# Expert layers of a hybrid block: tokens sorted without padding, (tile, expert) pairs instead of padded tiles

### What is the reference?

```
logits = xt @ Wg                       # 4096 tokens, 8 experts
probs = jax.nn.softmax(logits, axis=-1)
pT = probs.T
_, top_idx = jax.lax.top_k(pT, cap)    # cap = 512: each expert takes its 512 likeliest tokens
sel = zeros((E, T), bool).at[arange(E)[:, None], top_idx].set(True)
masked = jnp.where(sel, pT, -jnp.inf)
assigned = sel.any(axis=0)
tok2exp = jnp.where(assigned, jnp.argmax(masked, axis=0), jnp.argmax(pT, axis=0))
weights = jnp.take_along_axis(probs, tok2exp[:, None], axis=1)[:, 0]
for e in range(E):
    gate = jnp.where(tok2exp == e, weights, 0.0)
    h = jax.nn.gelu(xt @ W1[e], approximate=False) @ W2[e]     # 128 -> 256 -> 128
    out = out + gate[:, None] * h
```

### What was edited?

The sorted list has no padding any more: the part of an expert starts where that of the one before ends, so the 4096 tokens fill 32 tiles exactly, and 32 tiles per layer are gathered and transposed, in 11 turns. A tile can hold tokens of several experts, so the products run over 39 pairs (tile, expert): pair k belongs to the expert e for which it is due and to tile k - e, and its result is stored as tile k of `routed_out`. The transposed tiles are kept in SBUF (`sorted_xT`, 46 places, of which 7 lie ahead of tile 0), and the first product takes its tile through a register as well as the weights. There are still 13 turns of three pairs; the last two gather nothing. The one-hot tables are 32 instead of 39 columns wide; the starts are a plain running sum; the pair table is computed ahead of `source` instead of behind it. The weights are loaded by 16 DMAs, in reversed order of experts, where three loaded them before, and TensorE's register load now stands ahead of the first products of a turn, where it stood ahead of the second.

```diff
@@ -54,7 +54,8 @@
     F = W1.shape[2]
     FC = F // P
     CAP = max(1, T // E)
-    RT = (T + E * (P - 1)) // P
+    RT = NT + E - 1
+    TURNS = -(-NT // 3)
     DI, TAPS = w_conv.shape
     NB = DI // P
     N = A_log.shape[1]
...
@@ -112,7 +113,7 @@
         early = r_delta[:, 1, :]
         mask, qk_s, ov_s = early[:, 0:S], early[:, S:S + D], early[:, S + D:S + 2 * D]
         wconv_row = early[0:1, 512:512 + TAPS * DI].rearrange("p (k c) -> p k c", k=TAPS)
-        kcmp = early[:, 1536:1536 + RT * E].rearrange("p (k e) -> p k e", e=E)
+        kcmp = early[:, 1536:1536 + RT * (E - 1)].rearrange("p (k e) -> p k e", e=E - 1)
         ktab = early[:, 1856:1856 + RT]
         bff2_s = early[0:3, 2048:2048 + D]
         bff2_hi = early[0:3, 2176:2176 + D // 2].bitcast(BF16)
...
@@ -164,10 +165,12 @@
         reached = carve(4480, 3, 2, P)
 
         xin = carve(4096, 2, 3, P)
-        rxT = carve(4864, 3, P)
+        sorted_xT = r_xm[:, :, :].rearrange("p b t -> p (b t)")[:, 0:(RT + E - 1) * P].rearrange(
+            "p (k t) -> p k t", t=P)
 
         place = carve(3872, NT).bitcast(I32)
         tile_no = carve(3904, NT).bitcast(I32)
+        pair_at = carve(4000, NT)
         tile_b = carve(3936, NT // 2).bitcast(BF16)
         place_b = carve(3968, NT // 2).bitcast(BF16)
         W1x = carve(0, 3, F)
...
@@ -212,8 +215,7 @@
         enough = sb("enough", [P, 3])
         digit = sb("digit", [P, 1])
         e8i = sb("e8i", [P, E], I32)
-        padded = sb("padded", [P, E + 1], I32)
-        ones_e = sb("ones_e", [P, E + 1])
+        ones_e = sb("ones_e", [P, E])
         starts = sb("starts", [P, E + 1])
         gate = sb("gate", [P, NT])
         pos = sb("pos", [P, NT], I32)
...
@@ -444,9 +446,9 @@
                 s_router, 16)
 
             def experts(n):
-                sp.dma_start(W1s, W1.rearrange("e d f -> d e f")).then_inc(s_experts[n], 16)
-                for c in range(FC):
-                    sp.dma_start(W2s[:, :, c, :], W2[:, c * P:(c + 1) * P, :].rearrange("e p d -> p e d")).then_inc(
+                for e in range(E):
+                    sp.dma_start(W1s[:, E - 1 - e, :], W1[e]).then_inc(s_experts[n], 16)
+                    sp.dma_start(W2s[:, E - 1 - e], W2[e].rearrange("(c p) d -> p c d", p=P)).then_inc(
                         s_experts[n], 16)
 
             experts(0)
...
@@ -535,7 +537,7 @@
             pool.sem_inc(s_first_const, 1)
             ch.step(pool.memset(not_before_b[:, :], -1.0))
             ch.step(pool.memset(resets[:, :, :], 1.0))
-            ch.step(pool.memset(padded[:, :], 0))
+            ch.step(pool.memset(starts[:, :], 0.0))
             ch.step(pool.memset(ones_e[:, :], 1.0))
             ch.step(pool.memset(ones_b[:, :], 1.0))
             ch.step(pool.memset(ones_row[:, :], 1.0))
...
@@ -551,9 +553,11 @@
                               allow_small_or_imprecise_dtypes=True))
             ch.step(pool.memset(same_expert[:, :], 1.0))
             ch.step(pool.iota(digits[:, :], [[1, 3]], base=1, channel_multiplier=0))
-            ch.link(pool.iota(kk[:, :, :], [[P, RT], [0, E]], base=0, channel_multiplier=0,
+            ch.link(pool.iota(kk[:, :, :], [[1, RT], [-1, E]], base=-1, channel_multiplier=0,
                               allow_small_or_imprecise_dtypes=True))
 
+            ch.step(pool.iota(kk[:, :, E - 1], [[-1, RT]], base=RT - 1, channel_multiplier=0,
+                              allow_small_or_imprecise_dtypes=True))
             ch.step(pool.affine_select(out=not_before_b[:, :], in_=not_before_b[:, :], compare_op=ALU.is_ge,
                                        fill=0.0, base=0, pattern=[[-1, P]], channel_multiplier=1))
             ch.step(pool.memset(resets[:, :, 0:1], 0.0))
...
@@ -579,10 +583,10 @@
 
                 pool.wait_ge(f.source, 1)
                 pool.wait_ge(f.kept, 16)
-                for i in range(RT // 3):
+                for i in range(TURNS):
                     if i > 1:
                         pool.wait_ge(f.x_ps, i - 1)
-                    for s in range(3):
+                    for s in range(min(3, NT - i * 3)):
                         k = i * 3 + s
                         pool.indirect_dma_start(out=xin[:, i % 2, s, :], out_offset=None, in_=normed_rows,
                                                 in_offset=bass.IndirectOffsetOnAxis(ap=source[:, k:k + 1],
...
@@ -1098,10 +1102,9 @@
                 dve.wait_ge(f.counts, DIGITS + 3)
                 ch.link(totals_scan())
 
-                ch.step(V.tensor_scalar(e8i[:, :], incl[:, :, NT - 1], float(P - 1), None, ALU.add))
+                ch.step(V.tensor_tensor_scan(starts[:, 1:E + 1], ones_e[:, :], incl[:, :, NT - 1], 0.0, ALU.mult,
+                                             ALU.add))
                 ch.link(V.tensor_tensor(fC, incl, within, ALU.add))
-                ch.link(V.tensor_scalar(padded[:, 1:E + 1], e8i[:, :], -P, None, ALU.bitwise_and))
-                ch.link(V.tensor_tensor_scan(starts[:, :], ones_e[:, :], padded[:, :], 0.0, ALU.mult, ALU.add))
                 ch.link(V.tensor_tensor(fC, fC, over_tiles(starts[:, 0:E]), ALU.add))
                 ch.link(V.tensor_tensor(fC, fC, mine, ALU.mult))
                 with nc.allow_low_precision(reason="whole numbers"):
...
@@ -1114,7 +1117,7 @@
                 ch.link(V.tensor_copy(place_b, place))
                 dve.wait_ge(f.kept, 16)
                 dve.wait_ge(s_tables, 2 * n + 2)
-                eights = (NT // R8, RT, R8)
+                eights = (NT // R8, NT, R8)
 
                 def each(v):
                     return col(v.rearrange("p (q r) -> p q r", r=R8), 2).broadcast_to([P, *eights])
...
@@ -1128,43 +1131,55 @@
                     V.tensor_tensor(hot_place[:, q], places,
                                     col(place_b[:, q * R8:(q + 1) * R8], 1).broadcast_to([P, P, R8]),
                                     ALU.is_equal).then_inc(f.hot_place, 1)
-                dve.wait_ge(f.source_ps, 1)
-                ch.link(V.tensor_scalar(ktab[:, :], bank[2][:, RT:2 * RT], float(P), None, ALU.mult))
-                V.tensor_tensor(source[:, :], ktab[:, :], bank[2][:, 0:RT], ALU.add).then_inc(f.source, 1)
-
-                ch.link(V.tensor_tensor(kcmp[:, :, :], col(starts[:, 1:E + 1]).broadcast_to([P, RT, E]), kk[:, :, :], ALU.is_le))
+
+
+                ch.step(V.tensor_scalar(pair_at, tl_b, float(E), float(P), ALU.add, ALU.mult))
+                ch.link(V.tensor_copy(e8i[:, :], starts[:, 1:E + 1]))
+                ch.link(V.tensor_scalar(e8i[:, :], e8i[:, :], P.bit_length() - 1, None, ALU.logical_shift_right))
+                ch.step(V.tensor_tensor(pos[:, :], pos[:, :], pair_at, ALU.add))
+                ch.link(V.tensor_tensor(kcmp[:, :, :], col(e8i[:, 0:E - 1]).broadcast_to([P, RT, E - 1]),
+                                        kk[:, :, 0:E - 1], ALU.is_gt))
                 ch.link(V.tensor_reduce(ktab[:, :], kcmp[:, :, :], AX, ALU.add))
-                ch.link(V.tensor_scalar(ktab[:, :], ktab[:, :], float(E - 1), None, ALU.min))
+                ch.link(V.tensor_tensor(ktab[:, :], ktab[:, :], kk[:, :, E - 1], ALU.min))
 
                 three = ktab[:, :].rearrange("p (i s) -> p i s", s=3)
                 ch.link(V.scalar_tensor_tensor(out=three[:, :, 1], in0=three[:, :, 2], scalar=float(E),
                                                in1=three[:, :, 1], op0=ALU.mult, op1=ALU.add))
                 V.scalar_tensor_tensor(out=etab[:, :], in0=three[:, :, 1], scalar=float(E), in1=three[:, :, 0],
                                        op0=ALU.mult, op1=ALU.add).then_inc(f.routed, 1)
-
-                def turned_tiles(i, first=False):
+                dve.wait_ge(f.routed, 2)
+                dve.wait_ge(f.source_ps, 1)
+                ch.link(V.tensor_scalar(ktab[:, 0:NT], bank[2][:, NT:2 * NT], float(P), None, ALU.mult))
+                V.tensor_tensor(source[:, :], ktab[:, 0:NT], bank[2][:, 0:NT], ALU.add).then_inc(f.source, 1)
+
+                def turned_tiles(i, first=False, turned=3):
                     three = dve.value_load(etab[0:1, bass.ds(i, 1)], min_val=0, max_val=E ** 3 - 1)
-                    who = [three % E, three // E % E, three // (E * E)]
+                    behind = [three % E, three // E % E, three // (E * E)]
                     if not first:
                         dve.wait_ge(f.h_ps, i * 3)
                     for s in range(3):
-                        V.tensor_copy(W1x[:, s:s + 1], W1s[:, bass.ds(who[s], 1), :])
-                    dve.wait_ge(f.x_ps, i + 1)
-                    V.tensor_copy(rxT, bank[6][:, 0:3 * P].rearrange("p (s t) -> p s t", s=3)).then_inc(f.x, 1)
-
-                def tiles(i, more):
-                    if more:
-                        turned_tiles(i + 1)
+                        last = V.tensor_copy(W1x[:, s:s + 1], W1s[:, bass.ds(behind[s], 1), :])
+                    if turned:
+                        dve.wait_ge(f.x_ps, i + 1)
```

(67 more changed lines are left out.)

### What did one profiled run look like?

How to read it: one execution, slowest core, us unless ns; L and a number is a source line. 1 busy time by engine, 2 the same in 40 slices (tenths; PEclk the granted TensorE clock), 3 DMA queues, 4 the chain that set the end, 5 groups by cost and what they waited for, 6 DMA issues and landing times.

```text
span 904.0 us, 14462 instructions
## 1 busy us (share of the span) xinstructions
PE 656.2 (73%) x4523; PEld 533.0 (59%) x4524; DVE 689.5 (76%) x1736; ACT 557.0 (62%) x1183; POOL 457.6 (51%) x314
## 2 busy tenths in 40 slices
PE   3897116873989698989899999989899960169600
PEld 2786005861433387878888888878677740068500
DVE  7775884446987699999999999999987668834222
ACT  1565401332789999999999999999455543113200
POOL 4000005737500199899999989899410000067374
PEclk9999556996999799999999999999999985569955
DMA  8000301341100233332333333334400003024333
GB/s 227 14 0 1 94 0 44 102 82 50 44 2 8 39 94 106 99 111 97 107 102 104 106 96 111 100 106 126 120 1 1 1 1 93 0 52 109 72 99 81
DMA packets 62054, 63.37 MB, mean 70 GB/s; under 512 B 9223, under 2 KB 42826, under 8 KB 61994
## 3 DMA queue, kind: packets, MB, share of 16 engines
q1 hardware_dynamic: 57450, 53.30, 20.3%
q0 software_dynamic: 4544, 9.32, 4.8%
HBM read 50.93 MB, written 11.67 MB: 69 GB/s over the span
## 4 chain that ended last, share of the span: by engine, by line
ACT 36%; PE 24%; DVE 17%; POOL 12%; issue 7%; DMA 2%; DVEq 0%; POOLq 0%; SPq 0%; ACTq 0%
ACT work L819 16%; POOL work L587 8%; ACT dBuT L802 8%; ACT wfold L802 8%; POOL r_zs L592 5%; DVE work L1032 4%; PE bank L1781 3%; PE bank L1769 1%; PE decay_ps L1769 1%; PE decay_ps L1726 1%; PE bank L1608 1%; PE bank L1525 1%; PE decay_ps L1642 1%; DVE work L1306 1%; PE bank L1598 1%
## 5 line engine op out<-in xcount | busy, mean ns | idle before, releaser
L1306 DVE TENSOR_TENSOR_SCAN work<-work,decay_ps 128x1024 f32<-128x1024 f32 x128 | 291.7, 2280 | 7.1 <-issue 3.2
L587 POOL DMA_INDIRECT work<-normed_rows,source x78 | 75.0, 961 | 271.5 <-DVE source L1133 248.4
L613 POOL TENSOR_TENSOR work<-work,C_bc 128x1024 f32<-128x1024 f32 x86 | 203.8, 2372 | 14.8 <-DVE work L1306 9.9
L819 ACT ACTIVATE work<-r_delta,Aneg 128x510 f32<-128x510 f32 x256 | 170.4, 718 | 1.7 <-DVE work L1289 1.0
L1696 PE MATMUL bank<-ident,work 128*128 128x128 f32 x1024 | 132.8, 273 | 0.0
L1696 PEld LDWEIGHTS bank<-ident,work 128*128 128x128 f32 x1024 | 116.0, 142 | 0.2 <-POOL work L613 0.2
L613 POOL TENSOR_TENSOR work<-work,win_s 128x1024 f32<-128x1024 f32 x42 | 99.7, 2373 | 7.3 <-DVE work L1306 5.1
L697 ACT ACTIVATE work<-bank 128x256 f32<-128x256 f32 x78 | 30.0, 384 | 91.6 <-PE bank L1545 88.6
L802 ACT ACTIVATE dBuT<-duT,B_T 128x256 f32<-128x256 f32 x192 | 83.4, 505 | 0.0
L802 ACT ACTIVATE wfold<-duT,B_T 128x256 f32<-128x256 f32 x192 | 83.3, 504 | 0.1
L592 POOL DMA_INDIRECT r_zs<-routed_out,pos x64 | 60.6, 947 | 41.7 <-DMA routed_out<-work 22.8
(11 more groups left out here) (289 smaller groups left out, 1410.7 us busy)
## 6 DMA issues: line engine op xcount, KB each, us to landing
C_bc<-routed_out SPq DMA_DIRECT2D x86, 256.0 KB, 3.1
win_s<-routed_out SPq DMA_DIRECT2D x42, 256.0 KB, 3.1
routed_out<-work SPq DMA_DIRECT2D x26, 192.0 KB
normed_rows<-r_zs SPq DMA_DIRECT2D x2, 2048.0 KB, 8.8
X<-in_L_attn_a_input_data SPq DMA_DIRECT2D x4, 512.0 KB, 6.0
r_du<-in_L_ffn_W SPq DMA_DIRECT2D x2, 1024.0 KB, 7.1
r_du<-in_L_ffn_W SPq DMA_DIRECT2D x4, 512.0 KB, 8.9
out<-X SPq DMA_DIRECT2D x8, 256.0 KB, 2.3
```

Of the source, the lines that this page charges most:

```text
L587: pool.indirect_dma_start(out=xin[:, i % 2, s, :], out_offset=None, in_=normed_rows, in_offset=bass.IndirectOffsetOnAxis(ap=source[:, k:k ...
L613: pool.tensor_tensor(h[:, m % 4], h[:, m % 4], col(C_bc[m % 3]).broadcast_to([P, NB, G]), ALU.mult).then_inc(c_hC, 1)
L819: last = A(o, d, ACT.Exp, scale=Aneg[:, b, n:n + 1])
L1306: V.tensor_tensor_scan(h[:, m % 4].rearrange("p b t -> p (b t)"), decay[:, m % 2].rearrange("p b t -> p (b t)"), decay_ps[:, m % 2].rearra ...
```

### How fast was the old version?

| | |
|---|---|
| median of 3 runs | 904.44 us (904.38 to 904.58) |
| span of the profiled execution | 904.0 us |
| DVE busy | 689.5 us (76%) |
| PE busy | 656.2 us (73%) |
| ACT busy | 557.0 us (62%) |
| POOL busy | 457.6 us (51%) |
| chain that ended last | ACT 36%, PE 24%, DVE 17%, POOL 12%, issue 7%, DMA 2% |
| gathers by `source` (L587) | 78 of 961 ns, 8% of the chain |
| gathers by `pos` (L592) | 64 of 947 ns, 5% of the chain |

### What did the forecast say?

The prediction took GpSimd's gathers to bound both expert layers. Per layer it summed 1.4 us from the loop and 0.6 us ahead of the gathers, 4.0 us over two layers, giving 900.4 us, range 897.5 to 903.5.

### What happened to the run time?

The edit saved 0.98% of the run time.

The changed kernel takes 896.13 us (895.64 to 897.17), the kernel before 904.51 us (904.38 to 905.98) in the same comparison: ratio 0.9902, interval 0.9887 to 0.9917. A second comparison gave 895.7 against 905.05 us, 0.9886 (0.9862 to 0.9909).

What follows compares the result with a forecast made beforehand.

Steps and rivals of the forecast that it cites:

- The gathers set the pace in the kernel before: Both expert layers: GpSimd's gathers, 3.79 us per turn of three tiles, pace the loop; TensorE could turn in 3.55 us.
- 8.8 were forecast: Gathers in each expert layer: seven fewer at 1.263 us each, so the last one starts 8.8 us sooner.
- The step that failed: End of each layer's loop: of 8.8 us saved on gathers, 1.4 us remains after two turns and register loads.
- two turns of 3.55 us: Behind the last gather: turns 11 and 12 follow at TensorE's pace, 7.1 us, leaving about 1.7 of 8.8 us.
- The 1.4 us itself: Gather and product loop: net gain of 1.4 us a layer, about 1.7 us less some 0.3 for register loads.
- 0.3 us for register loads ahead of the first products: TensorE's products in each layer: register loads now ahead of the first products cost some 0.3 us.
- 0.6 us a layer ahead of the gathers: Before the first gather: tables of 32 columns instead of 39 save 0.3 us, two small operations gone another 0.3.
- VectorE's idle time: Ahead of the source list: the moved pair table's added operations, estimated at 2.3 us, fit into 3.20 us idle.
- The way to slower: TensorE's turn grows to 4.2 us and sets the pace, losing 5.1 us less 0.6 a layer, 913 us; slower: chance 0.10.

### Why was the prediction half right: the direction, not the size?

**The cause of the gain.** The kernel became faster by 8.4 us (904.51 to 896.13) mainly because it gathers 32 tiles in each expert layer and not 39. The seven that went were the last ones. GpSimd needs 1.26 us for each, and the slots that held no token all fetched row 0, which lands late. With those seven gathers and their transposes left out of the kernel before, and nothing else of the change, it took 897.7 us against 905.8 (its last products then work on old rows). The changed kernel with seven gathers of row 0 added again took 907.4 us, and with seven gathers of 896 different rows 899.4. The rest of the gain, 1.3 us a layer, lies ahead of the gathers. The weights' new loading, 16 transfers for three, was not run by itself; neither kernel shows a wait for it.

**What the steps are worth.** Mean time from the first gather by the source list to the first gather of results, over all layers profiled:

| kernel | us a layer | step |
|---|---|---|
| before | 60.96 | |
| empty slots fetch rows 0 to 127 (two such runs) | 59.40 | 1.6: no repeated row |
| changed kernel with seven gathers more, of different rows | 58.68 | 0.7: in the main the place of the register load, see below |
| changed kernel | 57.27 | 1.4: seven gathers fewer |

To these 3.7 us come 1.3 us a layer ahead of the first gather. Half the differences of the median times give 1.0 us for the first step (905.4 to 903.3) and 1.7 for the last (899.4 to 896.1): the steps are known to about half a microsecond.

**"The gathers set the pace in the kernel before" was right.** In the second layer the last gather starts 39.07 us after the first (827.97 after 788.90), for 47.98 before: 8.9 us sooner, where 8.8 were forecast.

**The step that failed: the forecast took the end of the loop in the kernel before as free of anything that the change takes away.** It said that 8.8 us of gathers go and that 7.4 come back behind the last gather (two turns of 3.55 us and 0.3 us of register loads), 1.4 us a layer in all. What it measured this against, one turn behind the last gather, it took as it stood. But in the second layer that gather's rows landed 4.72 us after its start, where the gathers of different rows take 2.4 us at the least and 2.6 in the median. The row stood in the chain of waits and was read as part of a fixed end. With these inputs 4 of the 39 tiles in the first layer and 2 in the second hold no token at all, and each of their 128 slots fetched row 0. With the empty slots of the kernel before spread over rows 0 to 127 (some tokens then get a wrong row), the stretch from the last gather to the first gather of results took 11.2 and 11.4 us instead of 12.6 and 12.2, and in the changed kernel with 39 gathers of different rows 10.5 and 10.8. Over the whole loop the kernel before paid 60.96 - 58.68 = 2.3 us a layer for which the forecast had no term.

**The 1.4 us itself came out, in part by luck.** From 39 to 32 gathers of different rows, the loop of the changed kernel falls from 58.68 to 57.27 us, and the stretch behind the last gather grows from 10.7 to 18.2 us on average, 7.6 for the 7.4 forecast. Two errors cancel in it. Turns that gather nothing stand 3.15 to 3.19 us apart and not 3.55, 0.8 us less for two; 3.55 was one interval of a stretch with gathers. But in the changed kernel TensorE lags behind the gathers: it starts the last tiles' transposes 3.7 us after the last gather, with 39 gathers 2.5 us after it, 1.2 us more. That gathers make the difference, and not transposes, shows with the transposes put back into the last turns without gathers: 3.26 and 3.22 us apart, 895.5 us.

**"0.3 us for register loads ahead of the first products" was right for one turn that nothing else holds up, and had no term for the other side.** Written out and with the loads a turn ahead, the changed kernel's last two turns stood 2.88 us apart on average, 3.19 without. In the kernel before the early load alone took 906.3 against 905.4 us, ratio 1.0004 (0.9987 to 1.002): no cost where the gathers set the pace. And with the load out of the way, the second products start 0.38 us behind late transposes instead of 0.9.

**"0.6 us a layer ahead of the gathers" was too little.** The stretch went from 50.40 to 49.13 us, 1.3 us. The tables and the two operations were counted; the 32 products that make the source list were not. They have 64 columns instead of 78 and took 4.05 us instead of 4.83, at a granted clock of 0.50. With the tables at 39 columns again, the stretch was 50.05 and 50.23 us. The pair table, moved in front of the source list, did fit into VectorE's idle time, which fell from 3.20 to 0.38 us.

**The way to slower, a register load that lengthens TensorE's turn to 4.2 us, didn't come about.** In the first profile of the changed kernel, the turns from the third on stand 3.15 to 3.86 us apart. But the margin was small: TensorE's turns and the gathers' 3.79 us are nearly equal. With TensorE's loop written out it waited for six more gathers in the first layer, and the time stayed at 896.4 us.

**What stays open.** Of the 0.7 to 0.8 us a layer between the kernel before with spread rows and the changed kernel with 39 gathers, moving the last transposes between the products gave 0.1 to 0.2 us (902.9 against 903.3 us), and the register load's place about 0.5 by the traces; no run has both. Single loops scatter by up to 1 us from one execution to the next, because single transfers land late: one of the changed kernel's four loops is 58.1 us and not 56.9 to 57.1, with a store of results that took 3.55 us to land for the usual 2.04. The 0.6 us at the very end appear in all kernels with 32 gathers a layer (47.9 to 48.1 us from the first gather of results to the end) and in none with 39 (48.6). They lie behind the start of the very last gather, 9.25 us from the end for 9.9; why wasn't tried.

### What carries over to other kernels?

Ask what the padding of an index list points to: empty slots that all name one row are dearer than slots that name different ones, most of all at the end of a loop, where nothing hides them. When a producer gets shorter, price the end that is left by turns that have no producer's work in them and by how far the consumer lags, and look whether the end of the loop before holds a late landing that goes away with it. And before you take time out of one of two engines with nearly equal pace, work out how far the other allows it.

### What did the runs show of the hardware that was not expected?

- An indirect DMA of 128 rows of 512 bytes lands 2.4 us (the least) to 2.6 us (the median) after its start when the rows differ, 2.48 us for the last gather of seven added ones; that same gather took 5.04 us when its 128 rows were one row, and 6.40 us when the gathers before it fetched that row as well. The DMA engines were busy 96% of the time at 67 GB/s in the worst case, 31% at 90 GB/s with the empty slots spread. The Trainium skill, DMA: Bandwidth & Descriptors, section Anatomy of one DMA, gives a fixed 2.0 us and the bytes at 436 GB/s; an estimate from these figures for 64 KB is 2.15 us. The traces agree for different rows, nearly; for repeated rows they take two to three times that, and the measurement decides.
- The 32 products of the source list, each with its weight load, take 4.83 / 32 = 151 ns each with 78 columns and 4.05 / 32 = 127 ns with 64, both at a granted clock of 0.50, the lower level of 1.2 GHz: 14 columns cost 24 ns. The Trainium skill, TensorE: Matmul & The Clock Gate, section Back-to-back issue gap, gives N/1.2 ns for a product of N columns by itself at that level; an estimate from it for 14 columns is 12 ns. The traces show twice that, in products whose both operands are read with a step of eight elements; whether the step is the reason wasn't tried.
- A wait for late gathers can cost TensorE twice. With the row-0 gathers it waited 1.28, 2.04 and 2.17 us for the last three turns' rows in the first layer; the granted clock, 1.00 until then, was 0.59 over the next 4 us, and 12 second products took 2.77 us instead of 1.5. In the second layer, after waits of 1.25, 2.62 and 1.04 us, it stayed at 1.00. The first layer:

```profile
194.00:198.00 4.00, 3.31 (x16) 3.31 (x17) 0.56 (x1) 0.00 (x0) 0.00 (x0) 0.59 0.18 53
```
